# Input and output as column planes, an in-order outer subtraction, and conv 1 products without the zero rows

## The edit

- x is rearranged on the host: for each image, row parity and channel, all even columns lie in one plane of 28 x 29 cells (a zero cell after each row) and all odd columns in another (a zero cell before each row), so one DMA brings an image with 6,512 contiguous bytes for each partition; before, two DMAs did so. The result leaves as column planes too, by one DMA for each half, and is put in order on the host.
- The outer subtraction reads both planes and writes `x_outer` plane after plane; before, it read interleaved columns and wrote with the two planes alternating.
- ScalarE's last activation writes `out_sb` in order; before, it interleaved the columns.
- Conv 1's products leave out the zero row: in half 0 the `far` = 0 products (first row pair) and in half 1 the `far` = 1 products (last row pair) are 28 columns narrower. The product over the whole width is done first in each half.
- GpSimd no longer zeroes the edge columns of `x_sb`; ScalarE no longer issues half of the first load.

```diff
 XBUFS = 2
+ROWS, COLUMNS = 56, 56
 TBUFS = 4
...
-OUTER = {1: {0: 0, 3: 1}, 2: {3: 0, 0: 1}}
+OUTER = {1: {3: 0, 0: 1}, 2: {3: 0, 0: 1}}
...
 def residual_block(nc, x, w1, w2, params, out):
-    N, C, H, W = x.shape
+    N, _, C, _ = x.shape
+    H, W = ROWS, COLUMNS
     P = 2 * C
...
     HPLANE = NP * (WQ + 1) + 1
+    XPLANE = NQ * (WQ + 1) + 1
...
-        x_sb = sb("x_sb", [P, XBUFS, NQ, W + 2])
+        x_sb = sb("x_sb", [P, XBUFS, 2 * (XPLANE + 1)])
         x_outer = sb("x_outer", [P, 2, NQ, WQ])
...
         z = sb("z", [P, 2, 2, MAXN])
-        out_sb = sb("out_sb", [P, 2, NQ // 2, W])
+        out_sb = sb("out_sb", [P, 2, 2, (NQ // 2) * WQ])
...
-        x_zeroed = sem("x_zeroed")
         mat_zeroed = sem("mat_zeroed")
...
-        x_rows = x.rearrange("n c (j p) w -> n p c j w", p=2)
-        out_rows = out.rearrange("n c (j p) w -> n p c j w", p=2)
+        x_rows = x.rearrange("n p c r -> n (p c) r")
+        out_rows = out.rearrange("n p c s (h r) -> n (p c) h s r", h=2)
...
+        def x_planes(k, step):
+            cells = x_sb[:, k % XBUFS, 0:2 * step].rearrange("p (s r) -> p s r", s=2)
+            return cells[:, :, 0:NQ * (WQ + 1)].rearrange("p s (j c) -> p s j c", c=WQ + 1)
         def x_columns(k, parity):
-            return x_sb[:, k % XBUFS, :, 1:W + 1].rearrange("p j (q s) -> p j q s", s=2)[:, :, :, parity]
+            return x_planes(k, XPLANE + 1)[:, parity, :, 0:WQ]
...
-        def load_parity(eng, n, k, parity):
-            eng.dma_start(x_sb[parity * C:parity * C + C, k % XBUFS, :, 1:W + 1],
-                          x_rows[n, parity]).then_inc(x_in[k % XBUFS], 16)
+        def load(eng, n, k):
+            eng.dma_start(x_sb[:, k % XBUFS, :], x_rows[n]).then_inc(x_in[k % XBUFS], 16)
...
             def store(n, half):
-                j0, j1 = HALF2[half]
                 wait(sp, out_ready, 2 * n + half + 1)
-                for parity in range(2):
-                    sp.dma_start(out_rows[n, parity][:, j0:j1, :],
-                                 out_sb[parity * C:parity * C + C, half]).then_inc(stored[half], 16)
+                sp.dma_start(out_rows[n][:, half], out_sb[:, half]).then_inc(stored[half], 16)
             sp.dma_start(bn[:], params).then_inc(bn_in, 16)
-            load_parity(sp, 0, 0, 0)
+            load(sp, 0, 0)
             sp.dma_start(w_raw[2][:], w2).then_inc(w_in[2], 16)
...
                     wait(sp, tx_ready["outer"], s + 3 - XBUFS)
-                    for parity in range(2):
-                        load_parity(sp, s + 2, k + 2, parity)
+                    load(sp, s + 2, k + 2)
                 if there_is(s, s - 2):
...
             for half in range(2):
-                sp.wait_ge(stored[half], 32 * N)
+                sp.wait_ge(stored[half], 16 * N)
...
             nc.gpsimd.memset(wmat[1][:], 0.0).then_inc(mat_zeroed, 1)
-            nc.gpsimd.memset(x_sb[:, :, :, 0:1], 0.0).then_inc(x_zeroed, 1)
-            nc.gpsimd.memset(x_sb[:, :, :, W + 1:W + 2], 0.0).then_inc(x_zeroed, 1)
             for t in (x_hi, x_lo):
...
-                dve.wait_ge(x_in[k % XBUFS], (n - k % XBUFS) * (32 // XBUFS) + 32)
+                dve.wait_ge(x_in[k % XBUFS], (n - k % XBUFS) * (16 // XBUFS) + 16)
                 wait(dve, res_ready, 2 * (n - TBUFS) + 2)
...
                 wait(dve, xlo_ready["outer"], n)
-                rows = x_sb[:, k % XBUFS]
-                if is_step(n, 0):
-                    dve.wait_ge(x_zeroed, 2)
-                nc.vector.tensor_tensor(x_outer[:].rearrange("p s j q -> p j q s"),
-                                        rows[:, :, 0:W].rearrange("p j (q s) -> p j q s", s=2),
-                                        rows[:, :, 2:W + 2].rearrange("p j (q s) -> p j q s", s=2),
+                cells = x_planes(k, XPLANE)
+                nc.vector.tensor_tensor(x_outer[:], cells[:, :, :, 0:WQ], cells[:, :, :, 1:WQ + 1],
                                         ALU.subtract).then_inc(tx_ready["outer"], 1)
...
             act.dma_start(w_raw[1][:], w1).then_inc(w_in[1], 16)
-            load_parity(act, 0, 0, 1)
...
                 act.wait_ge(outer[2], 2 * n + half + 1)
-                wait(act, stored[half], 32 * n)
-                nc.scalar.activation(
-                    out_sb[:, half].rearrange("p j (q s) -> p s j q", s=2),
-                    psum[:, half, EVEN:ODD + 1, 0:(j1 - j0) * WQ].rearrange("p s (j q) -> p s j q", q=WQ),
-                    ACT.Relu).then_inc(out_ready, 1)
+                wait(act, stored[half], 16 * n)
+                nc.scalar.activation(out_sb[:, half], psum[:, half, EVEN:ODD + 1, 0:(j1 - j0) * WQ],
+                                     ACT.Relu).then_inc(out_ready, 1)
...
                 width = (r1 - r0) * WQ
-                todo = [(far, t, w) for far in range(2) for t, w in passes]
+                whole = 1 - half if conv == 1 else 0
+                todo = [(far, t, w) for far in (whole, 1 - whole) for t, w in passes]
                 for at, (far, t, w) in enumerate(todo):
-                    moving = t[:, r0 + far:r1 + far, :].rearrange("p r q -> p (r q)")
-                    ins = nc.tensor.matmul(psum[:, half, bank, 0:width], w[:, i, far, :], moving,
+                    j0, j1 = r0 + far, r1 + far
+                    if conv == 1:
+                        j0, j1 = max(j0, 1), min(j1, NQ + 1)
+                    moving = t[:, j0:j1, :].rearrange("p r q -> p (r q)")
+                    first = (j0 - far - r0) * WQ
+                    ins = nc.tensor.matmul(psum[:, half, bank, first:first + (j1 - j0) * WQ],
+                                           w[:, i, far, :], moving,
                                            start=not onto and at == 0, stop=at == len(todo) - 1,
...
     given = {name: np.asarray(a) for name, a in inputs.items()}
-    arrays = {"x": np.ascontiguousarray(given["x"])}
+    batch, channels, height, width = given["x"].shape
+    planes = np.transpose(given["x"].reshape(batch, channels, height // 2, 2, width // 2, 2), (0, 3, 1, 5, 2, 4))
+    even = np.pad(planes[:, :, :, 0], ((0, 0),) * 4 + ((0, 1),)).reshape(batch, 2, channels, -1)
+    odd = np.pad(planes[:, :, :, 1], ((0, 0),) * 4 + ((1, 0),)).reshape(batch, 2, channels, -1)
+    between = ((0, 0),) * 3
+    arrays = {"x": np.concatenate([np.pad(even, between + ((0, 1),)), np.pad(odd, between + ((0, 3),))], axis=3)}
     for layer in (1, 2):
...
              for name, a in arrays.items()}
-    out = nc.dram_tensor("out_dram", arrays["x"].shape, F32, kind="ExternalOutput").ap()
+    out = nc.dram_tensor("out_dram", (batch, 2, channels, 2, height * width // 4), F32, kind="ExternalOutput").ap()
     residual_block(nc, dram["x"], dram["w1"], dram["w2"], dram["params"], out)
     result = run_bass_kernel_spmd(nc, [{f"{name}_dram": a for name, a in arrays.items()}], core_ids=[0])
-    return result.results[0]["out_dram"]
+    found = result.results[0]["out_dram"].reshape(batch, 2, channels, 2, height // 2, width // 2)
+    return np.ascontiguousarray(np.transpose(found, (0, 2, 4, 1, 5, 3))).reshape(batch, channels, height, width)
```

## The program it belongs to

```python
def _conv3x3(x, w):      # N=32, C=64, H=W=56
    return jax.lax.conv_general_dilated(x, w, window_strides=(1, 1), padding=((1, 1), (1, 1)),
                                        dimension_numbers=('NCHW', 'OIHW', 'NCHW'))
def _bn(x, gamma, beta, mean, var):
    inv = gamma * jax.lax.rsqrt(var + 1e-05)
    return x * inv[None, :, None, None] + (beta - mean * inv)[None, :, None, None]

out = jax.nn.relu(_bn(_conv3x3(x, w1), g1, b1, m1, v1))
out = _bn(_conv3x3(out, w2), g2, b2, m2, v2)
return jax.nn.relu(out + x)
```

## Where the time went without the edit

| | before |
|---|---|
| device time, median of 3 (lowest to highest) | 620.58 us (619.97 to 620.64) |
| span of the profiled execution | 618.4 us |
| TensorE (PE) busy, share | 594.2 us, 96% |
| VectorE (DVE) busy, share | 585.9 us, 95% |
| ScalarE (ACT) busy, share | 476.4 us, 77% |
| 16 DMA engines, mean busy share in the steady part (60 to 600 us) | 0.54 |
| granted TensorE clock, mean (of full speed) | 0.991 |

### Its profile

One profiled execution on the slowest core, in us unless ns is written; L12 is line 12 of the kernel. 1 busy time (PEld: TensorE's weight loads), 2 busy tenths in 40 slices (PEclk: granted clock), 3 DMA queues, 4 the chain that ended last, 5 costly groups with the idle time before them and its releaser, 6 DMA issues.

```text
span 618.4 us, 8933 instructions
## 1 busy us (share of the span) xinstructions
PE 594.2 (96%) x2962; PEld 540.8 (87%) x2962; DVE 585.9 (95%) x475; ACT 476.4 (77%) x730; POOL 21.0 (3%) x30
## 2 busy tenths in 40 slices
PE   6779999999999999999999999999999999999996
PEld 2668988999998899898898999889989889899885
DVE  6899999999999999999999999999999999999963
ACT  5677878877787877787887778787778788777874
POOL 7600000000000000000000000000000000000000
PEclk9789999999999999999999999999999999999999
DMA  9445666445656546566645565654655664552125
GB/s 151 52 53 79 89 95 103 83 76 88 94 78 104 93 74 92 78 86 96 104 77 79 86 94 80 104 91 73 93 80 83 99 104 77 79 83 45 29 53 104
DMA packets 232891, 52.26 MB, mean 85 GB/s; under 512 B 232496, under 2 KB 232624, under 8 KB 232880
## 3 DMA queue, kind: packets, MB, share of 16 engines
q1 hardware_dynamic: 230928, 51.42, 54.1%
q10 hardware_dynamic: 1952, 0.70, 0.6%
HBM read 26.42 MB, written 25.69 MB: 84 GB/s over the span
## 4 chain that ended last, share of the span: by engine, by line
PE 52%; DVE 24%; issue 12%; ACT 8%; DVEq 0%; ACTq 0%; POOL 0%
PE psum L679 52%; DVE psum L431 8%; DVE x_lo L417 8%; DVE h_lo L462 6%; ACT out_sb L606 3%; DVE x_outer L407 3%; ACT hidden L583 1%; ACT psum L557 1%; ACT z L577 1%; ACT z L578 1%; ACT x_hi L547 1%; ACT h_hi L568 1%; ACT w_mat L531 0%; POOL g_t L216 0%; DVE x_inner L392 0%
## 5 line engine op out<-in xcount | busy, mean ns | idle before, releaser
L679 PE MATMUL psum<-x_hi,w_hi 128*128 128x420 f32 (+1 forms) x512 | 181.4, 354 | 13.1 <-DVE x_lo L417 8.9
L679 PE MATMUL psum<-x_hi,w_lo 128*128 128x420 f32 (+1 forms) x512 | 179.2, 350 | 0.0
L679 PE MATMUL psum<-x_lo,w_hi 128*128 128x420 f32 (+1 forms) x512 | 178.5, 349 | 0.0
L431 DVE TENSOR_TENSOR psum<-psum,z 128x784 f32<-128x784 f32 (+1 forms) x128 | 127.8, 998 | 16.8 <-ACT out_sb L606 11.8
L679 PEld LDWEIGHTS psum<-x_hi,w_hi 128*128 128x128 f32 x512 | 97.2, 190 | 24.0 <-issue 16.4
L407 DVE TENSOR_TENSOR x_outer<-x_sb 128x1568 f32<-128x1568 f32 x32 | 98.7, 3084 | 0.0
L679 PEld LDWEIGHTS psum<-x_hi,w_lo 128*128 128x128 f32 x512 | 97.4, 190 | 0.9
L679 PEld LDWEIGHTS psum<-x_lo,w_hi 128*128 128x128 f32 x512 | 97.2, 190 | 0.9
L679 PE MATMUL psum<-t_inner,w_mat 128*128 128x392 f32 x256 | 94.7, 492 | 1.1 <-ACT psum L557 1.1
L606 ACT ACTIVATE out_sb<-psum 128x784 f32<-128x784 f32 x64 | 57.2, 894 | 48.6 <-PE psum L679 48.5
L577 ACT ACTIVATE z<-psum,bias 128x392 f32<-128x392 f32 (+1 forms) x128 | 75.6, 590 | 23.8 <-PE psum L679 21.2
(11 more groups left out here) (69 smaller groups left out, 751.0 us busy)
## 6 DMA issues: line engine op xcount, KB each, us to landing
out_dram<-out_sb SPq DMA_DIRECT2D x128, 196.0 KB, 3.3
x_sb<-x_dram SPq DMA_DIRECT2D x63, 392.0 KB, 6.6
x_sb<-x_dram ACTq DMA_DIRECT2D x1, 392.0 KB, 7.2
w_raw<-w_dram ACTq DMA_DIRECT2D x1, 288.0 KB, 4.1
w_raw<-w_dram SPq DMA_DIRECT2D x1, 288.0 KB, 8.4
bn<-params_dram SPq DMA_DIRECT2D x1, 132.0 KB, 3.6
```

Source lines behind the costliest of these rows:

```text
L431: nc.vector.tensor_tensor(psum[:, half, EVEN:ODD + 1, 0:width], t1, z[:, half, :, 0:width], ALU.add).then_inc(joined[conv], 1)
L679: ins = nc.tensor.matmul(psum[:, half, bank, 0:width], w[:, i, far, :], moving, start=not onto and at == 0, stop=at == len(todo) - 1, skip ...
```

## Measured

The edit saved 3.9% of the run time.

The kernel after the change takes 596.12 us (median of 4 runs, 595.71 to 596.26) against 620.50 us before, a ratio of 0.9609 (95% interval 0.9595 to 0.9622): 24.4 us less. The profiled execution's span went from 618.4 to 594.3 us.

What follows compares the result with a forecast made beforehand. TensorE was taken to bound the steady part, with VectorE's chain setting each step's start; columns 9.7, boundary wait 10 and start 2.5 us sum to 22 us saved, so 598.5 us, between 593 and 607.

Steps and rivals of the forecast that it cites:

- TensorE and VectorE together bound the steady part: Steady steps: TensorE's products run back to back, but VectorE's addition in PSUM delays each step's start by about 0.3 us.
- The wait at the step boundary: TensorE's wait for VectorE's addition, 0.34 us, should vanish as the outer subtraction gets 1.2 us shorter: 31 times, about 10 us.
- The columns: 24 conv 1 products an image lose 28 columns, 0.013 us each: 0.3 us an image, 9.7 us over 32 images.
- The feared floor of 0.18 us for a 364-column product: Conv 1's narrowed products: if the weight load keeps them at 0.18 us, half of the 9.7 us column gain is lost.
- the two terms: On TensorE's path, 9.7 us from narrower conv 1 products and about 10 us from the vanished boundary wait, summed.
- the in-order `out_sb` write is off the path: ScalarE's in-order write of the result was said to lie off the path that sets the time; no gain counted.
- The start: TensorE waits 8.9 us in two pieces for `x_lo`, each behind an outer subtraction: two times 1.2 us, about 2.5 us saved.
- The end: Larger DMA pieces are off the path; at most the last store ends some tenths of a us sooner.
- The rival that the one large load lands late: VectorE waits for the whole-image load every step, 0.6 us more than is saved: about 640 us; chance of slower 0.02.
- The rival that another chain (ScalarE's) keeps part of the wait: At the step boundary ScalarE's chain takes over and the wait stays in part: 603 to 609 us; no separate chance given.

## Review

### Why the prediction was right in its result, and where its steps were off

The prediction gave 598.5 us, between 593 and 607, and the kernel takes 596.12 us. The main cause of the gain is the outer subtraction on VectorE. It wrote its two result planes in alternation, element by element, and took 3.01 us; in order it takes 1.78 us. In the kernel before it stood on the chain that set most steps (21 of the 28 from 60 to 580 us): TensorE's first 48 products, ScalarE's `out_sb`, VectorE's addition in PSUM (`join`), outer subtraction, `h_lo`, `x_lo` and a second `join`, 18.3 us round, with TensorE waiting at its end. Put back alone into the changed kernel, the old order made it 612.2 us, 16.1 us more than 596.12; made alone in the kernel before, the new order took it from 620.4 to 606.1 us.

- **That TensorE and VectorE together bound the steady part: right.** A recorded wait of 0.15 to 0.18 us at a step boundary, beside an engine that is 96% busy, looked like little, but the chain of waits followed back from the last instruction went through TensorE for 52% of the span before and 93% after.
- **The wait at the step boundary (said: 0.34 us a step, 10 us in all, vanishes): right, and a little small.** With the in-order subtraction alone the step fell from 18.29 to 17.90 us, 0.39 us, 12 us over 31 steps. The 0.34 us were read at one boundary, where two starts are 0.52 us apart instead of 0.18; that was the longest of those that the trace shows from 60 to 580 us (0.40 to 0.52, mean 0.48). Left out was that the first product behind a wait also took 0.27 us until the next start instead of 0.19. 0.30 + 0.08 us is the 0.39 us measured, but for rounding.
- **The columns (said: 0.013 us for each of 24 products an image, 9.7 us): mechanism right, size too high.** With the in-order subtraction already in, the narrow products took the step from 17.90 to 17.63 us, 0.27 us, 8.0 us in the 29 steps between the third and the last outer subtraction; the two kernels' times differ by 7.5 us, 606.05 against 598.52, as the third outer subtraction began 0.67 us later (40.98 against 41.65 us), 0.45 us of it because the second took longer (see the start). In the trace 420, 392 and 364 columns start every 0.190, 0.178 and 0.167 us, so 28 columns are worth 0.011 to 0.012 us: the estimate had divided a distance that contains a part independent of the columns. The feared floor of 0.18 us for a 364-column product (half of the term lost) isn't there.
- **That the two terms can be added: right only together.** The sum in the prediction took the columns as worth the same with and without the other part. Alone, the narrow products saved 4.4 us (616.09 against 620.44 us): half of them stand beside the chain through VectorE, and TensorE's mean start distance at the boundary grew from 0.48 to 0.63 us. With the subtraction out of the way the chain runs through TensorE alone and all of them count. The columns came to their full size because both parts were made.
- **That the in-order `out_sb` write is off the path: wrong for the kernel before, right for the kernel after.** ScalarE's `out_sb` stood on the chain before, with 0.9 us in 21 of 28 rounds. With the rest of the change in and the old subtraction put back, the in-order write took 0.83 us, and the round was 0.08 us shorter by it. With the new subtraction the chain no longer runs through it.
- **The start (said: twice 1.2 us, 2.5 us): nearly right in sum, one term off and one left out.** Up to the third outer subtraction the change saved 2.1 us. The first outer subtraction began 0.53 us earlier (11.80 to 11.27 us), which the prediction had not counted; the kernels with the old load had it at 11.60 to 11.81 us, those with the new one at 10.86 to 11.27. It took 1.10 us less (3.78 to 2.68), the second only 0.66 us less (4.54 to 3.88). The second runs beside GpSimd's `w_lo` subtraction, and is longer by about what is left of that when it starts: after the change 3.88 - 1.78 = 2.10 us with 2.23 us left of `w_lo`, before 4.54 - 3.01 = 1.53 us with 1.78 left. In three further kernels, with one or both compute changes in the old layout, it was 1.34, 1.79 and 1.79 us longer with 1.46, 1.92 and 2.07 us left. That VectorE is held up there is inferred from these overlaps; no run moved `w_lo` away. The Trainium skill (SBUF — State Buffer, "Summary: rules for kernel authors") says that where a VectorE operation has two SBUF inputs and a GpSimd one reads SBUF, the second to issue is blocked until the first finishes; these traces agree with it to 0.3 us.
- **The end (said: the last store ends some tenths sooner): mis-sized.** From TensorE's last product to the end of the span it is 4.1 us instead of 5.6 us, 1.5 us less. With both compute changes and the old layout it stayed 5.6 us, so this is the layout's: one DMA of long rows (2.8 us from issue to landing) in place of two of 224-byte rows, issued about 0.6 us apart (3.3 us each).
- **The rival that the one large load lands late: did not occur.** A load of 814 KB lands in 4.3 us, one of 392 KB took 6.6 us before, and from 60 to 560 us VectorE waits for ScalarE alone. In the steady part the whole layout change (loads, stores, host planes) is worth at most 0.6 us: with the old layout and both other changes the step was 17.63 us against 17.61.
- **The rival that another chain (ScalarE's) keeps part of the wait: did not occur.** From 60 to 560 us TensorE has no wait after the change, and ScalarE holds 1% of the chain. Before the change ScalarE's instructions carried every fourth round; with the in-order subtraction alone, too, no wait of TensorE is left at any of these boundaries.

That the forecast lies within 2.4 us of the result is in part luck, as its misses cancel. Made one after the other, the in-order subtraction gave 14.4 us where boundary and start had been put at 12.5, the narrow products then 7.5 us where 9.7 had been said, and the layout 2.4 us where nothing had been counted: 24.3 us in place of 22.

Why the alternating write costs 1.2 us was measured apart, with subtractions of the same size: 2.91 to 2.93 us where each write goes to another 16 bytes than the one before it (alternating planes, or a stride of four elements), and 1.78 to 1.79 us where two follow each other into the same 16 bytes (in order, runs of two, a stride of two). The Trainium skill (SBUF — State Buffer, "Specifications (TRN2)") gives SBUF 16-byte cachelines that need at least two hits each for full bandwidth; for the writes and for the strided reads these durations agree. Two read streams that alternate between planes element by element still took 1.81 us, which a rule of two consecutive hits doesn't explain: here the measurement decides, and what keeps those reads fast stays open.

### What to carry to other kernels

Where one engine is 95% busy and another too, follow the chain of waits before adding up savings: a gain on one engine counts only for the part that stands on the chain (0.13 of 0.28 us a step here, with the narrow products alone), and the same gain counts in full once the other engine has slack. Look for VectorE operations of equal size and unequal duration; here the order of one operation's access pattern (two planes one after the other instead of element by element) gave 14.4 of 24.4 us by itself, without any change of layout. For what is only paid once, count the DMAs behind the last result.

### What the runs showed of the hardware

- A VectorE subtraction of 128x1568 in f32 takes 1.78 us with in-order operands, and 2.93 us with a stride of 16 bytes on both its reads or on its writes; a stride of 8 bytes is free on the write side (1.79 us), and so is one on the read side (1.78 us in the kernel with the in-order subtraction alone).
- Element-by-element alternation between two planes costs on the write side (2.91 us) and next to nothing on the read side (1.81 us).
- f32r products with a weight load ahead of each start every 0.190, 0.178 and 0.167 us at 420, 392 and 364 columns, at a granted clock of 1.00 (2.4 GHz), although the records of the weight loads stay 0.19 us long.
- Halving the DMA engines' busy share, from 0.58 to 0.26 of 60 to 560 us, with the compute changes in both kernels, changed the step by at most 0.02 us.
